# Head-blocked attention scores over groups of 32 dims, and a new order for the first steps

**Profiler page.** The page is one execution under the profiler, slowest core; times in us unless marked ns, Lnnn a source line. Parts: engine busy times, 40 slices in busy tenths (PEclk is TensorE's granted clock), DMA queues, the critical chain, the costliest instruction groups (busy, mean ns, idle before and its releaser), DMA issues.

```text
span 204.9 us, 4531 instructions
## 1 busy us (share of the span) xinstructions
PE 184.4 (90%) x1441; PEld 152.5 (74%) x1441; DVE 130.2 (64%) x529; ACT 109.4 (53%) x278; POOL 92.5 (45%) x114
## 2 busy tenths in 40 slices
PE   7597998999999979999999999989999989999830
PEld 3265876988889634799999999985886546998830
DVE  3768986777979586566787776641759884434210
ACT  2322473555556482478888888870165723564510
POOL 3690100222213314777777777531212227777650
PEclk9969999999999997999999999999999999999995
DMA  4999995000000000126995999503300333379300
GB/s 127 266 422 453 413 449 253 13 16 13 0 14 16 26 18 13 51 54 215 335 399 147 297 356 297 97 18 93 123 3 0 102 104 110 104 212 317 124 19 0
DMA packets 13135, 31.20 MB, mean 152 GB/s; under 512 B 2439, under 2 KB 6949, under 8 KB 12469
## 3 DMA queue, kind: packets, MB, share of 16 engines
q1 hardware_dynamic: 10773, 26.22, 35.9%
q0 software_dynamic: 2336, 4.66, 8.6%
HBM read 27.72 MB, written 3.67 MB: 153 GB/s over the span
## 4 chain that ended last, share of the span: by engine, by line
PE 64%; DVE 12%; DMA 7%; issue 7%; POOL 5%; ACT 1%; POOLq 1%; SPq 1%; DVEq 0%
PE psS L1600 10%; PE psO L1632 9%; PE psS L1434 6%; PE psT L1321 6%; PE psO L1460 5%; PE psT L1600 5%; DMA xs<-rows,token 3%; PE psT L1447 3%; POOL xs L519 2%; PE psT L1363 2%; POOL out L526 2%; PE psS L1691 2%; DVE smax L692 2%; PE psX L1583 2%; DMA x<-in_x 2%
## 5 line engine op out<-in xcount | busy, mean ns | idle before, releaser
L519 POOL DMA_INDIRECT xs<-rows,token x35 | 34.1, 973 | 23.2 <-issue 7.6
L479 POOL TENSOR_TENSOR rstd<-rstd,neghalf 128x1 f32<-128x1 f32 (+1 forms) x14 | 10.6, 759 | 62.4 <-DVE rstd L590 62.4
L1321 PE MATMUL psT<-idle_ones 128*128 128x512 bf16 x94 | 25.2, 415 | 1.0 <-POOL idle_ones L467 1.0
L526 POOL DMA_INDIRECT back<-vblk,dest x20 | 20.1, 1005 | 10.6 <-issue 5.9
L1184 ACT ACTIVATE prob<-prob 128x616 f32<-128x616 f32 x16 | 11.5, 717 | 15.0 <-DVE prob L699 14.9
L1321 PEld LDWEIGHTS psT<-idle_ones 128*128 128x128 bf16 x94 | 9.5, 105 | 11.7 <-issue 3.6
L1632 PE MATMUL psO<-over_w,xbo 128*128 128x128 f32 x128 | 17.1, 277 | 1.0 <-DVE vblk L974 1.0
L692 DVE TENSOR_REDUCE smax<-psS 128x8 f32<-128x616 f32 x16 | 12.8, 797 | 8.1 <-PE psS L1435 7.7
L1434 PE MATMUL psS<-kblk,qT 128*128 128x512 f32 x32 | 17.7, 635 | 0.0
L1460 PE MATMUL psO<-vblk,probT 128*128 128x18 f32 (+1 forms) x140 | 16.7, 260 | 0.0
L1460 PEld LDWEIGHTS psO<-vblk,probT 128*128 128x128 f32 x140 | 16.7, 192 | 0.0
(11 more groups left out here) (262 smaller groups left out, 435.7 us busy)
## 6 DMA issues: line engine op xcount, KB each, us to landing
over_w<-in_wgu SPq DMA_DIRECT2D x12, 412.0 KB, 4.3
over_w<-in_dw SPq DMA_DIRECT2D x12, 324.0 KB, 5.8
wgu<-in_wgu SPq DMA_DIRECT2D x2, 1648.0 KB, 11.1
dw<-in_dw SPq DMA_DIRECT2D x1, 2592.0 KB, 18.6
w<-in_w SPq DMA_DIRECT2D x1, 2576.0 KB, 27.9
w<-in_w SPq DMA_DIRECT2D x1, 2048.0 KB, 22.8
over_w<-in_w SPq DMA_DIRECT2D x4, 322.0 KB, 5.4
kblk<-back SPq DMA_DIRECT2D x8, 128.0 KB, 2.6
```

What stands on the lines that cost most here:

```text
L479: pool.tensor_tensor(r, r, neghalf[0:r.shape[0], 0:r.shape[1]], ALU.pow).then_inc(rstd_ready, 1)
L519: pool.indirect_dma_start(xs[t % RING][:, 0:width], None, source, bass.IndirectOffsetOnAxis(ap=token[l][:, t:t + 1], axis=0)).then_inc(gat ...
L526: pool.indirect_dma_start(target, bass.IndirectOffsetOnAxis(ap=dest[l][:, t:t + 1], axis=0), y[l][t % len(y[l])], None, bounds_check=targe ...
L1321: pe.matmul(bank[:, :].rearrange("p (k t) -> p k t", k=4), idle_ones[:, :], idle_ones[:, :].unsqueeze(1).broadcast_to([P, 4, P]), start=Tr ...
```

**Timings so far.**

| | before |
|---|---|
| time, median of 3 runs | 206.31 us (205.89 to 207.11) |
| time of the profiled execution | 206.69 us |
| span of the profile | 204.9 us |
| TensorE matmuls busy | 184.4 us (90%) |
| VectorE busy | 130.2 us (64%) |
| ScalarE busy | 109.4 us (53%) |
| GpSimd busy | 92.5 us (45%) |
| chain that ended last, by engine | PE 64%, DVE 12%, DMA 7%, issue 7%, POOL 5% |

**Task.**

```python
q = layer_norm(layernorm(x)) @ Wq + bq            # 1024 x 128
k = layer_norm(ctx) @ Wk + bk                     # 2 x 77 x 128
v = layer_norm(ctx) @ Wv + bv
q, k, v = (t.reshape(b, -1, 16, 8) for t in (q, k, v))
probs = softmax(einsum('bnhc,bmhc->bhnm', q, k) / sqrt(8))
x = x + einsum('bhnm,bmhd->bnhd', probs, v).reshape(b, n, 128) @ Wo + bo
x = x + mixture0(layernorm(x))                    # 8 experts, 2 chosen for each token
h = layernorm(x)
x = x + softmax(h @ ctx.T * 128 ** -0.5) @ ctx    # second attention, one head
x = x + mixture1(layernorm(x))                    # 8 experts, 1 chosen for each token
```

**Modification.** The masked keys now hold 4 copies per batch instead of 16, 308 columns instead of 1,232: a score matmul contracts 32 dims (four heads) instead of 128.

The values of both batches are multiplied after the scores of steps 1 and 2 and go to banks of their own; each of their matmuls makes only the columns used. The turns of the probabilities run three steps behind the scores until step 5 and two steps behind after that. The context is loaded from ScalarE's queue. The centred context for the second attention, its transposes and its copy move from the first steps into the first mixture and ahead of the second attention.

```diff
+RG = 32
+HG = RG // DH
+WG = HG * M
-        kblk = sb("kblk", [P, B, H, M])
+        held = sb("held", [P, C * 2 * D])
+        kblk = held[:, 0:B * WG].rearrange("p (b h m) -> p b h m", b=B, h=HG)
...
-            sp.dma_start(ctx[:, :, :], ctx_in.rearrange("b m d -> m b d")).then_inc(ctx_s, 16)
+            act.dma_start(ctx[:, :, :], ctx_in.rearrange("b m d -> m b d")).then_inc(ctx_s, 16)
...
             dve.wait_ge(kT_ready, 1)
-            for half in range(2):
-                some = slice(HH * half, HH * (half + 1))
-                if half == 0:
-                    queries(0, psO)
-                dve.tensor_tensor(kblk[:, 0, some, :], kT[:, 0:1, :].broadcast_to([P, HH, M]),
-                                  cst("headmask")[:, some].unsqueeze(2).broadcast_to([P, HH, M]), ALU.mult
-                                  ).then_inc(kblk_ready[0], 1)
+            dve.tensor_tensor(kblk[:, 0, :, :], kT[:, 0:1, :].broadcast_to([P, HG, M]),
+                              cst("headmask").unsqueeze(2).broadcast_to([P, HG, M]), ALU.mult
+                              ).then_inc(kblk_ready[0], 1)
+            queries(0, psO)
             queries(1, psX)
...
             for g in range(G):                       # VectorE
                 scores(g)
-                if g < B:
-                    values(g)
-                if g == 0:
-                    centred_context()
-
+                if g == 1:
+                    values(0)
                 if g == 2:
-                    plain_context()
-                    centred_gates()
                     query_stats(1)
                 if g == 3:
                     query_rows(range(CB, C))
+                    centred_gates()
                 if g == 5:
+                    heads(0)
                     queries(2, psX)
-                if g >= 4 and g % 2 == 0:
+                if g >= 6 and g % 2 == 0:
                     heads((g - 4) // 2)
...
             def values(b):                           # TensorE
+                near = NEAR * DH
                 for j in range(J):
-                    last = pe.matmul(psT[:, P * j:P * (j + 1)], cvT[b][:, P * j:P * (j + 1)], wv, start=True, stop=True)
+                    columns = wv.rearrange("p (s k) -> p s k", s=2)[:, :, DH * j:DH * j + near]
+                    last = pe.matmul((b4, b5)[b][:, 2 * near * j:2 * near * (j + 1)], cvT[b][:, P * j:P * (j + 1)],
+                                     columns, start=True, stop=True)
...
-                keys = kblk[:, b, HH * s:HH * (s + 1), :].rearrange("p h m -> p (h m)")
-                pe.matmul(psS[g % 2][:, 0:512], qT[:, P * c:P * (c + 1)], keys[:, 0:512], start=True, stop=True)
-                pe.matmul(psS[g % 2][:, 512:W], qT[:, P * c:P * (c + 1)], keys[:, 512:W], start=True, stop=True
-                          ).then_inc(s_ps, 1)
+                for i in range(2):
+                    dims = slice(RG * (2 * s + i), RG * (2 * s + i + 1))
+                    last = pe.matmul(psS[g % 2][:, 512 * i:512 * i + WG], qT[dims, P * c:P * (c + 1)],
+                                     kblk[dims, b, :, :].rearrange("p h m -> p (h m)"), start=True, stop=True)
+                last.then_inc(s_ps, 1)
...
-            values(0)
             pe.wait_ge(kT_ready, 1)
             queries(1, psX)
...
             for g in range(G):
                 scores(g)
-                if g == 1:
-                    values(1)
-                    plain_context()
+                if 1 <= g <= B:
+                    values(g - 1)
+                if g == 6:
+                    heads_turned(0)
                 if g >= 7 and g % 2 == 1:
                     heads_turned((g - 5) // 2)
                     rows_turned_for_gate((g - 7) // 2)
-                if g >= 2:
+                if 3 <= g < 6:
+                    turn(g - 3)
+                if g >= 6:
                     turn(g - 2)
-                if g >= 3:
+                if 4 <= g < 6:
+                    attend(g - 4)
+                if g == 5:
+                    turn(3)
+                    attend(2)
+                if g >= 6:
                     attend(g - 3)
...
+            plain_context()
             rows_begun()
             keep_warm(WARM_BETWEEN)
```

More of the change, by code:

```diff
@@ L57 @@
 NEG = -3.0e38
-CONST_PARTS = [("ident", P), ("headmask", H), ("blockmask", J * HH), ("before", P),
+CONST_PARTS = [("ident", P), ("headmask", HG), ("blockmask", J * HH), ("before", P),
                ("ones", P), ("iota", P), ("firsts", E), ("expert", E), ("estep", E), ("away", E), ("kstep", E * E),
@@ L214, in two_blocks @@
         x3T = qT[:, :].rearrange("p (c t) -> p c t", c=C)
-        ybk = kblk[:, :, :, :].rearrange("p b h m -> p (b h m)")[:, 0:C * 2 * D].rearrange(
-            "p (c j d) -> p c j d", c=C, j=2)
+        ybk = held[:, :].rearrange("p (c j d) -> p c j d", c=C, j=2)
         x2 = wgu[:, 0:N].rearrange("p (c d) -> p c d", c=C)
@@ L245, in two_blocks @@
         mis_onT, mis_out, mis_xT = psX[:, 0:128], psX[:, 128:256], psX[:, 256:384]
-        logit = [b3[:, 256 + E * c:256 + E * (c + 1)] for c in range(C)]
+        logit = [b3[:, 384 + E * c:384 + E * (c + 1)] for c in range(C)]
         logit[C - 2] = b4[:, 0:E]
@@ L501, in _ @@
             pool.wait_ge(kT_ready, 1)
-            pool.tensor_tensor(kblk[:, 1, :, :], kT[:, 1:2, :].broadcast_to([P, H, M]),
-                               cst("headmask").unsqueeze(2).broadcast_to([P, H, M]), ALU.mult
+            pool.tensor_tensor(kblk[:, 1, :, :], kT[:, 1:2, :].broadcast_to([P, HG, M]),
+                               cst("headmask").unsqueeze(2).broadcast_to([P, HG, M]), ALU.mult
                                ).then_inc(kblk_ready[1], 1)
@@ L622, in _ @@
                 normal(cn[:, b, :], ctx[:, :, :], cmv, crstd, b).then_inc(cn_ready, 1)
-            query_rows(range(0, 1))
             dve.wait_ge(small_s, 32)
@@ L629, in _ @@
                               ).then_inc(ctxT_ready, 1)
-            query_rows(range(1, CB))
+            query_rows(range(0, CB))
             dve.wait_ge(k_ps, 1)
@@ L652, in centred_gates @@
             def centred_gates():
+                dve.wait_ge(cT_ps, 1)
                 dve.scalar_tensor_tensor(out=gatec[:, :, :].rearrange("p l e -> p (l e)"),
@@ L658, in plain_context @@
             def plain_context():
-                dve.wait_ge(cT_ps, 1)
-                dve.tensor_copy(cT[:, :, :], psX[:, 0:B * M].rearrange("p (b m) -> p b m", b=B)).then_inc(cT_ready, 1)
+                dve.wait_ge(cT_ps, 2)
+                dve.tensor_copy(cT[:, :, :], b5[:, 0:B * M].rearrange("p (b m) -> p b m", b=B)).then_inc(cT_ready, 1)
             def values(b):
@@ L670, in values @@
                 for half in range(2):
-                    spread = psT[:, HH * DH * half:HH * DH * half + J * (D + DH)].rearrange("p (j k) -> p j k", j=J)
+                    spread = (b4, b5)[b][:, 0:J * 2 * NEAR * DH].rearrange("p (j s k) -> p j s k", j=J, s=2)[:, :, half, :]
                     blocks = vblk[:, b, half, :].rearrange("p (j k) -> p j k", j=J)[:, :, 0:NEAR * OW]
@@ L674, in values @@
                         blocks.rearrange("p j (h w) -> p j h w", w=OW)[:, :, :, 0:DH],
-                        spread[:, :, 0:NEAR * DH].rearrange("p j (h c) -> p j h c", c=DH), mask, ALU.mult)
+                        spread.rearrange("p j (h c) -> p j h c", c=DH), mask, ALU.mult)
                 last.then_inc(vblk_ready, 1)
@@ L688, in scores @@
             def scores(g):
-                s = psS[g % 2][:, 0:W].rearrange("p (h m) -> p h m", h=HH)
+                s = psS[g % 2][:, :].rearrange("p (r f) -> p r f", r=2)[:, :, 0:WG].rearrange(
+                    "p r (h m) -> p r h m", m=M)
+                top_of = smax[:, g % 2, :].rearrange("p (r h) -> p r h", r=2)
                 dve.wait_ge(s_ps, g + 1)
-                link(dve.tensor_reduce(smax[:, g % 2, :], s, AX.X, ALU.max))
+                link(dve.tensor_reduce(top_of, s, AX.X, ALU.max))
+                if g == B:
+                    values(1)
                 if g >= 9 and g % 2:
@@ L698, in scores @@
                     dve.wait_ge(pT_ps, g - 2)
-                dve.tensor_tensor(prob[:, g % 3, 0:W].rearrange("p (h m) -> p h m", h=HH), s,
-                                  smax[:, g % 2, :].unsqueeze(2).broadcast_to([P, HH, M]), ALU.subtract
+                dve.tensor_tensor(prob[:, g % 3, 0:W].rearrange("p (r h m) -> p r h m", r=2, h=HG), s,
+                                  top_of.unsqueeze(3).broadcast_to([P, 2, HG, M]), ALU.subtract
                                   ).then_inc(sub_ready, 1)
@@ L1011, in mix @@
                         weights_on_diagonal(n - 6)
+                    if l == 0 and n == 6 + C:
+                        centred_context()
                 if l == 0:
@@ L1180, in _ @@
                     gate_rows((g - 7) // 2)
-                if g >= 2:
-                    probabilities_turned(g - 2)
+                if g >= 3:
+                    probabilities_turned(g - (2 if g >= 6 else 3))
```

(38 more changed lines are left out.)

**Effect.** Change in run time: +13.1%.

The kernel with the change takes 234.29 us (median of 4 runs, 231.69 to 236.50), the kernel before 206.32 us in the same comparison: a ratio of 1.131, 95% interval 1.121 to 1.141. It is 28 us slower. The profiled execution took 236.50 us, its span is 234.6 us.

A forecast was written before the change was run, and what follows sets the result against it. The prediction took TensorE to bound the kernel from 28 to 60.5 us, busy 31.56 of 32.50 us. From 206.3 us it took 2.5 for the way in and 4.4 for the steady steps: 199.4 us, range 196.0 to 203.5.

The forecast's parts named there:

- steady steps: Attention steps from 28 to 60.5 us: overlapping 32-row score matmuls save 0.4 us in each of eleven, 4.4 us.
- The way in: Before the first score matmul: smaller masked keys and later values start the scores 2 to 3 us earlier, gain 2.5 us.
- The way to the other side: Bands do not overlap, array switches cost 0.3 us in 16 steps, way-in gain lost: about 210 us; slower had chance 0.06.
- Moved context turns: Context turns and copies moved ahead of the second attention should hide behind loads; nothing counted.

**Why the prediction was wrong.**

The forecast was faster, 199.4 us; the kernel became 28 us slower, outside the range of 196.0 to 203.5 us.

**The main cause.** TensorE's granted clock fell from 2.4 to 1.2 GHz at 16.5 us and stayed there for 85 us, to about 101.5 us, because the score matmuls over 32 rows no longer keep it up. A pair of attention steps took 10.33 us instead of 6.11, and the first mixture started 27.5 us later. The numbers that show it: with the score matmuls put back to all 128 rows (full height), and all else of the change kept (with the larger masked keys that this needs), the kernel took 206.8 us, like the kernel before (ratio 0.996). With the 32-row scores alone, in the old order, it took 240.9 us. With the whole change and six full-height matmuls of 512 columns, whose result nothing reads, added to each of 14 steps it took 216.3 us, with the clock at 2.4 GHz in the steps, in spite of 18 us of added work.

**The step that failed.** It is the largest term of the forecast's sum, 4.4 us saved in eleven steady steps, 0.4 us in each. It was worked out from durations at 2.4 GHz and counted on that clock after the change. The score matmuls were treated as work to be shortened; that the other matmuls' speed hung on them was not asked. In its place a step became (10.33 - 6.11) / 2 = 2.1 us longer. The profile before had a hint. TensorE stood idle for 1.39 us up to 10.69 us; then its clock was 0.50 from about 11.2 to 14.6 us, while it ran values and queries without a gap, and it rose again while the first full-height scores ran, which had started at 13.74 us (windows of the kernel before; the third number from the right is the granted clock):

```profile
11.50:12.00 0.50, 0.50 (x4) 0.50 (x4) 0.50 (x2) 0.00 (x0) 0.50 (x1) 0.50 0.99 422
...
14.00:15.00 1.00, 1.00 (x2) 0.30 (x2) 0.60 (x1) 0.00 (x0) 1.00 (x1) 0.68 0.99 422
```

In the new kernel the clock fell at 16.5 us, and the steps with 32-row scores did not bring it back. The Trainium skill, "TensorE: Matmul & The Clock Gate", Part 1, says of this gate that "the default state is throttled, and activity releases the throttle". The trace agrees that the low clock can last, but a TensorE that the profile calls busy did not release it here: it was busy 30.00 of 30.00 us from 30 to 60 us, at 1.2 GHz.

**The way in.** A gain of 2.5 us was forecast from smaller masked keys and values behind the scores. The first scores started 2.9 us earlier, at 10.84 us, and the masked keys fell from 3.10 to 0.48 us. The mechanism of this step was right; what it is worth in the total time is not shown, since the fall of the clock came right behind it.

**The steady steps at the full clock.** 0.4 us a step was forecast from overlap of the two bands of 32 rows. At 2.4 GHz, in the kernel with six added matmuls a step, the scores took 0.72 us instead of 1.15, 0.43 us less; but the first matmuls behind them took 0.14 to 0.15 us longer, so that about 0.28 us a step was left. The pair, less its added matmuls, is 52.25 - 44.12 - 2.59 = 5.54 us, beside 6.11: 0.29 us a step. The bands overlap in part, as assumed: over 128 rows the same two matmuls of 308 columns took 1.13 us. Even at the full clock the term was some 0.1 us a step too large. The Trainium skill, "TensorEngine Tiling (Array Packing)", Key Properties, says that tiles can load and multiply in parallel and that a change of the tiling mode drains the engine. The trace agrees with the first, with 0.72 us for what took 1.15; the 0.14 to 0.15 us lost behind the scores fit the second, but no row shows that it is a drain.

**What it would be at the full clock.** 216.28 - 14 x 1.30 = 198.1 us is an estimate from the kernel with six added matmuls in each of 14 steps, if nothing took their place and the clock stayed up. No run here reached it. That the forecast of 199.4 us lies near it does not bear out its terms: eleven steps at 0.29 us save 3.2 us and not 4.4, and the mean granted clock of that kernel, 0.987 beside 0.969 in the kernel before, may hold a part of the 8 us. With only two such matmuls a step one execution of four took 203.9 us, at a mean clock of 0.979, and the others 240.8 to 250.6.

**The way to the other side.** The forecast named bands that do not overlap and a switch of 0.3 us in each step, for 210 us. The bands do overlap, and what the first matmuls behind the scores lose is half of that; the loss came from another side.

**Moved context turns.** Nothing was counted for them, and this was right: from the start of the first mixture to the first scores of the second attention it takes 63.1 us after the change (110.4 to 173.5) and 63.4 us before (82.9 to 146.3). The late start of the first mixture is 27.5 of the 29.7 us between the two profiles; the rest lies behind those scores, and its cause stays open.

**What stays open.** Forty full-height matmuls issued once in the attention lifted the clock, and it fell again 4 us after them, but TensorE stood idle for 0.9 us in between. Whether steps with 32-row scores and no idle time at all could hold 2.4 GHz is not shown, nor whether 64 rows would do. The added matmuls were bf16 as well as full-height, the scores float32; only the kernel with its scores put back to 128 rows changes the height without the type. Why a busy TensorE was left at the low clock is not shown either.

**What to carry to other kernels.**

Before making matmuls smaller, read the granted clock beside the busy share, and ask which matmuls it rests on where it rises: a part of the work that looks like pure cost may be what keeps everything else at 2.4 GHz. Packing a contraction into bands of 32 rows saved some 0.3 us a step here as long as the clock was 2.4 GHz, and cost 28 us in all because it was not. Where such a change comes out slower, test it together with some full-height filler: if time falls when work is added, and the granted clock rises with it, the clock is the cause.

**What was not expected of the hardware.**

- TensorE ran 85 us at 1.2 GHz while the profile has it busy nearly all that time (30.00 of 30.00 us from 30 to 60 us).
- Twice the 32-row work, 2.35 us of scores in a step, did not lift the clock (one execution), and with six bf16 matmuls of 512 columns over 128 rows in each step (1.30 us) it stayed at 2.4 GHz.
- With two of them in each step the same program took 203.9 us in one execution and 240.8 to 250.6 us in three, some 37 to 47 us more, with mean granted clocks of 0.979 and of 0.775 to 0.820.
- Two 32-row float32 matmuls in neighbouring bands and own banks took 0.72 us where the same columns over 128 rows took 1.15, and the first matmuls over 128 rows behind them were 0.14 to 0.15 us late.
